# An LSTM's output gate turned by two matmuls with 64 stationary columns each instead of one with 128

## The chip, the cores and the metric

One Trainium2 chip, all 8 of its cores. Each core runs the same program on its own 4 of the 32 sequences (only the first stage also reads the others'). The metric is the device time in microseconds of the slowest core; the figure for a kernel is the median of its runs.

## What is computed

The reference is an audio tower: a convolution over 5 frames with a batch norm, one attention block, and an LSTM-like layer. The time of nearly the whole kernel is in the last one, which is a recurrence over 496 steps. At each step one of S = 4 "modules" (sets of weights) is chosen per sequence from the last state, and only its gates are used:

```python
def _lstm_activate(gates, c):
    i, f, g, o = jnp.split(gates, 4, axis=-1)
    c_new = jax.nn.sigmoid(f) * c + jax.nn.sigmoid(i) * jnp.tanh(g)
    h_new = jax.nn.sigmoid(o) * jnp.tanh(c_new)
    return (h_new, c_new)

def step(carry, x_t):
    h, c = carry
    sel_in = jnp.concatenate([h, c, x_t], axis=-1)
    logits = sel_in @ W_sel.T + b_sel
    onehot = jax.nn.one_hot(jnp.argmax(logits, axis=-1), Sx, dtype=x_t.dtype)
    g_all = jnp.einsum('bi,sgi->bsg', x_t, W_ih) + jnp.einsum('bh,sgh->bsg', h, W_hh) + b_ih + b_hh
    g = jnp.einsum('bsg,bs->bg', g_all, onehot)
    h2, c2 = _lstm_activate(g, c)
    return ((h2, c2), h2)
```

The hidden size is 128, a core has 4 sequences, and all matmuls that matter here are in float32.

## The kernel before, in words

Convolution, attention and the second layer norm fill the first 290 us. Then the recurrence starts; it is a loop `for t in range(T)` with T = 496, written out by hand for four engines that hand work to each other through semaphores. Nothing in a step can be done before the state h of the step before is there, except the parts of the gates that come from the bias and the input x, which `prepare` adds for the next group of four steps.

A step on TensorE, in the order of its program:

- `c_logits` (line 1051) adds the cell state's part to the scores of the four modules. It waits for ScalarE's copy `cs` (semaphore s_cc). Each module has a block of 32 columns of the array and 32 partitions of PSUM of its own (8 to 32 stationary columns are used).
- `state_part` (line 1037) for the bank g_lf (scores and forget gate) and then for g_ig (input and cell gates), and `state_part_o` (line 1044) for g_o. They wait for h (s_h). They too use blocks of 32 columns.
- `prepare` (lines 999 to 1013): bias or input parts of the next group.
- The *turn*. The activated gates stand with sequences and modules on the partitions and with the 128 channels, as two halves of 64, in the free dimension. A turn multiplies them by the 0/0.5 matrix `sel`, which picks each sequence's module, and brings them to channels on the partitions. The function `turn` does this for the cell state with a half in each matmul: 64 stationary columns, output to partitions 0 to 63 or 64 to 127, 4 moving columns. It is called for `vv` (forget part) and for `uu` (input part); both accumulate in chosen_c(t), 4 columns of the bank g_lf. Behind the second one s_hc is raised.
- The turn of the output gate (line 1101): `to`, all 128 channels, as stationary operand of one matmul, 4 moving columns, to chosen_o(t) in the bank g_o. It waits for s_to, and raises s_hin.
- `cr` (line 1106): the new cell state for all rows, from `c2` with 128 stationary columns (`picked`) and 64 moving ones. It waits for s_c2, and VectorE reads it in the next step.

TensorE executes a float32 matmul as two passes, so each shows in the trace as two weight loads (LDWEIGHTS) and two MATMULs.

ScalarE: `over` and `tf` from g_lf, `tig` from g_ig, `to` from g_o, then, when s_hc is raised, `tc` (line 1128, tanh of the new cell state, raises s_hin) and the copy `cs` (line 1129). VectorE: `sel`, `vv`, `uu` (line 1155), `c2` (line 1160), and `hs` (line 1163), which multiplies chosen_o by tc and writes h. It waits until both s_hin signals of the step are there:

```python
dve.wait_ge(s_hin, 2 * (t + 1))
nc.vector.scalar_tensor_tensor(seq_slots(hs, t + 1, 1)[:, 0, :], chosen_o(t), 0.5, tc[:, :], ALU.add, ALU.mult).then_inc(s_h, 1)
```

GpSimd adds h to the residual for 32 steps at a time, and SyncE stores it.

Of the kernel before, what the change touches and what calls it, by code (L numbers as in the profile page):

```python
# [34 lines left out]
HF = C // 2  # L35
# [19 lines left out]
ROW = 2 * B  # L55
# [8 lines left out]
def audio_tower(nc, x, tok_w, tok_v, attn_w, attn_b, w_ih, w_hh, w_choice, b_ih, b_hh, b_choice, consts, out):  # L64
# [9 lines left out]
    with stack:  # L74
        def sb(name, shape, dt=f32, on=stack):
            return on.enter_context(nc.sbuf_tensor(name, shape, dt))
# [4 lines left out]
        def sem(name):  # L81
            return stack.enter_context(nc.semaphore(name))
# [13 lines left out]
        def const(k):  # L96
            return kc[:, COLS[k]:COLS[k] + WIDTHS[k]]
# [833 lines left out]
        with ExitStack() as p:  # L931
# [7 lines left out]
            tig, tf, to = sb("tig", [C, 2 * HF], on=p), sb("tf", [C, HF], on=p), sb("to", [C, C], on=p)  # L939
# [13 lines left out]
            s_hin = sem("chosen_o_and_c_tanh_ready")  # L953
# [9 lines left out]
            def chosen_c(t):  # L963
                at = HF + S + B * (t % GROUP)
                return g_lf[t // GROUP % 2][:, at:at + B]

            def chosen_o(t):
                return g_o[t // GROUP % 2][:, C + B * (t % GROUP):C + B * (t % GROUP + 1)]
# [23 lines left out]
            def _(pe):  # L992
# [23 lines left out]
                def prepare(k, stage):  # L1016
                    ig, lf, o = g_ig[k % 2], g_lf[k % 2], g_o[k % 2]
                    if stage == 0:
                        bias_part(ig, IG)
                        bias_part(lf, LF)  # L1020
                        bias_part(o, O)
                    if stage == 1:
                        x_part(ig, IG, k, 0)
                        x_part(lf, LF, k, 0)
                    if stage == 2:
                        x_part(ig, IG, k, 1)
                        x_part(lf, LF, k, 1)
                    if stage == 3:
                        x_part_o(o, k)


                def state_part(bank, t, cols):
                    n, m = cols.stop - cols.start, ROW * (t % GROUP + 1)
                    for half in range(2):
                        at = WIN * (t // GROUP) + 1 - half
                        for s in range(S):
                            last = nc.tensor.matmul(bank[32 * s:32 * s + m, 0:n], hs[:, at:at + m], wh[:, s, half_cols(cols, half)],  # L1037
                                                    start=False, stop=True, skip_group_check=True)
                    return last

                def state_part_o(bank, t):
                    at, m = WIN * (t // GROUP) + 1, ROW * (t % GROUP + 1)
                    for s in range(S):
                        last = nc.tensor.matmul(bank[32 * s:32 * s + m, 0:C], hs[:, at:at + m], wh[:, s, W_O],  # L1044
                                                start=False, stop=True, skip_group_check=True)
                    return last

                def c_logits(t):
                    at, m = WIN * (t // GROUP), ROW * (t % GROUP + 1)
                    for s in range(S):  # L1050
                        nc.tensor.matmul(g_lf[t // GROUP % 2][32 * s:32 * s + m, 0:S], cs[:, at:at + m], wc[:, s, :],  # L1051
                                         start=False, stop=False, skip_group_check=True)


                def turn(bank, stat, which):
                    for half in range(2):
                        last = nc.tensor.matmul(bank[HF * half:HF * (half + 1), :], stat[:, :], which[:, half:ROW:2],  # L1057
                                                start=False, stop=True, skip_group_check=True)
                    return last

                pe.wait_ge(s_sc, SCALED)
                pe.wait_ge(s_bz, BIAS_STEPS)
                pe.wait_ge(s_pl, 1)
# [7 lines left out]
                for t in range(T):  # L1071
                    k, tt = divmod(t, GROUP)
                    ig, lf, o = g_ig[k % 2], g_lf[k % 2], g_o[k % 2]
                    if t:

                        pe.wait_ge(s_cc, t)
                        c_logits(t)

                        pe.wait_ge(s_h, t)
                        state_part(lf, t, LF).then_inc(s_f, 1)  # L1080
                        state_part(ig, t, IG).then_inc(s_ig, 1)
                        state_part_o(o, t).then_inc(s_o, 1)
                    else:
                        nc.tensor.matmul(cr[:, 0:HF], hs[:, 0:C], hs[:, 0:HF], start=True, stop=True).then_inc(s_ig, 1)  # L1084
                    if k + 1 < GROUPS:
                        prepare(k + 1, tt)

                    nxt = (tt + 1) % GROUP
                    picked = sel[tt] if t else const(K_SEL0)
                    which = picked[:, ROW * nxt:ROW * (nxt + 1)]  # L1090

                    if t:
                        pe.wait_ge(s_sel, t)
                        pe.wait_ge(s_v, t)
                        turn(chosen_c(t), vv, which)

                    pe.wait_ge(s_u, t + 1)
                    turn(chosen_c(t), uu, which).then_inc(s_hc, 1)

                    pe.wait_ge(s_to, t + 1)  # L1100
                    nc.tensor.matmul(chosen_o(t), to[:, :], which[:, 0:ROW:2], start=False, stop=True, skip_group_check=True).then_inc(s_hin, 1)  # L1101
                    if t + 1 < T:
                        if t:

                            pe.wait_ge(s_c2, t)
                        nc.tensor.matmul(cr[:, 0:HF], picked[:, :], (c2 if t else uu)[:, :], start=True, stop=True).then_inc(s_crep, 1)  # L1106
# [155 lines left out]
```

## Time and profile before

| | us |
|---|---|
| median of 3 runs | 1485.98 |
| lowest and highest | 1484.75, 1509.91 |
| the profiled execution's own time | 1489.55 |
| its span (first to last instruction, slowest core, core 7) | 1487.7 |
| spans of the 8 cores | 1476.8 to 1487.7 |

The profiled execution's own time is 1.85 us more than the span of its slowest core. In the timelines a row is a run of like instructions: its start, the time from the first one's start to the last one's end, the engine and the line. PE is TensorE's matmul, PEld its weight load, DVE is VectorE, ACT is ScalarE. Durations of PE rows contain a modelled end, and a run of four of them overlaps; what can be relied on are their starts, and the start of the instruction on another engine that waited for them.

### The profile page before, as it was taken

Reading aid. Unit: us, or ns where it says so; the run is one execution under the profiler, and the core shown is the slowest. Engines: PE = TensorE matmul, PEld = TensorE weight load, DVE = VectorE, ACT = ScalarE, POOL = GpSimd, SP = SyncE. Lnnn points to the kernel's source line nnn. Section 1 sums busy time; section 2 is a strip of 40 time slices with the busy share of each in tenths; the row PEclk is TensorE's granted clock in tenths of the full one; section 3 lists DMA queues with packets and bytes.
Section 4 is the critical chain, followed back from the end, with each engine's and each line's share of the span. In section 5 each row is a group of like instructions: output and inputs, shape, how many; then the busy total and the mean of one; then the engine's idle time right before and its main releaser. Section 6 shows DMA issues by size and latency. Waiting matters only on the chain.

```text
span 1487.7 us, 82984 instructions; the slowest of 8 cores (1476.8 to 1487.7 us)
## 1 busy us (share of the span) xinstructions
PE 1464.7 (98%) x37340; PEld 1204.3 (81%) x37340; DVE 634.6 (43%) x2783; ACT 713.2 (48%) x3750; POOL 67.1 (5%) x172
## 2 busy tenths in 40 slices
PE   8989999999999999999999999999999999999999
PEld 3345666688888888888888888888888888888887
DVE  1247776344444443344444444344344443433443
ACT  2245777444444444444444444444444444444443
POOL 4013111000000000000000000000000000000000
PEclk9999999999999999999999999999999999999998
DMA  9216330000000000000000000000000000000000
GB/s 222 83 22 62 43 43 2 2 4 6 4 6 4 6 4 4 6 4 5 4 6 4 6 4 6 4 6 4 6 4 6 4 6 4 6 4 6 4 6 4
DMA packets 13534, 23.75 MB, mean 16 GB/s; under 512 B 2284, under 2 KB 10620, under 8 KB 12924
## 3 DMA queue, kind: packets, MB, share of 16 engines
q1 hardware_dynamic: 13180, 18.44, 7.0%
q8 instruction: 294, 4.82, 1.3%
q14 instruction: 60, 0.49, 0.1%
HBM read 11.32 MB, written 1.02 MB: 8 GB/s over the span
## 4 chain that ended last, share of the span: by engine, by line
issue 75%; PE 5%; POOL 1%; POOLq 0%; DVE 0%; ACT 0%; DVEq 0%
PE g_lf L1057 1%; PE g_ig L1037 1%; PE g_o L1101 1%; POOL ob L988 1%; PE cr L1106 1%; PE g_lf L1037 1%; PE g_o L1044 0%; PE g_lf L1051 0%; PE g_ig L1006 0%; PE fill L995 0%; PE g_lf L1006 0%; PE g_o L1013 0%; PE g_ig L999 0%; PE g_o L999 0%; POOLq L931 0%
## 5 line engine op out<-in xcount | busy, mean ns | idle before, releaser
L1037 PE MATMUL g_ig<-wh,hs 128*16 128x128 f32 (+3 forms) x7920 | 311.9, 275 | 0.0
L1144 DVE TENSOR_SCALAR sel<-kc,behind 128x32 f32<-128x32 f32 x495 | 119.7, 242 | 428.7 <-ACT over L1117 428.7
L1117 ACT ACTIVATE over<-g_lf 128x4 f32<-128x4 f32 x495 | 86.7, 175 | 392.1 <-PE g_lf L1037 392.1
L1037 PE MATMUL g_lf<-wh,hs 128*16 128x68 f32 (+3 forms) x7920 | 210.5, 224 | 0.0
L1106 PE MATMUL cr<-c,sel 128*128 128x64 f32 x988 | 205.6, 290 | 0.0
L1044 PE MATMUL g_o<-wh,hs 128*16 128x128 f32 (+3 forms) x3960 | 201.4, 275 | 0.0
L1037 PEld LDWEIGHTS g_ig<-wh,hs 128*16 128x16 f32 (+3 forms) x7920 | 199.4, 101 | 0.9
L1101 PE MATMUL g_o<-sel,to 128*128 128x4 f32 x990 | 191.6, 264 | 0.0
L1128 ACT ACTIVATE tc<-g_lf 128x4 f32<-128x4 f32 x496 | 86.9, 175 | 214.4 <-PE g_lf L1057 214.4
L1163 DVE SCALAR_TENSOR_TENSOR hs<-g_o,tc 128x4 f32<-128x4 f32 x496 | 80.9, 163 | 220.9 <-PE g_o L1101 220.9
L1057 PEld LDWEIGHTS g_lf<-sel,vv 128*64 128x64 f32 x1980 | 106.8, 136 | 68.4 <-DVE sel L1144 30.8
L1121 ACT ACTIVATE tig<-g_ig 128x128 f32<-128x128 f32 x496 | 138.0, 278 | 36.4 <-PE cr L1084 4.7
L1101 PEld LDWEIGHTS g_o<-sel,to 128*128 128x128 f32 x990 | 148.1, 189 | 8.6
L1106 PEld LDWEIGHTS cr<-c,sel 128*128 128x128 f32 x988 | 150.8, 193 | 0.0
L1057 PE MATMUL g_lf<-sel,vv 128*64 128x4 f32 x1980 | 143.4, 207 | 1.5 <-issue 0.3
L1057 PE MATMUL g_lf<-sel,uu 128*64 128x4 f32 x1980 | 142.0, 210 | 0.0
L1125 ACT ACTIVATE to<-g_o 128x128 f32<-128x128 f32 x496 | 138.1, 278 | 1.2
L1155 DVE SCALAR_TENSOR_TENSOR uu<-tig 128x64 f32<-128x64 f32 x496 | 111.9, 226 | 50.2 <-ACT tig L1121 10.0
L1037 PEld LDWEIGHTS g_lf<-wh,hs 128*16 128x16 f32 (+3 forms) x7920 | 129.4, 100 | 0.1
L1160 DVE TENSOR_TENSOR c<-uu,vv 128x64 f32<-128x64 f32 x494 | 111.1, 225 | 17.0
L1044 PEld LDWEIGHTS g_o<-wh,hs 128*16 128x16 f32 (+3 forms) x3960 | 114.7, 101 | 0.7
L1051 PE MATMUL g_lf<-wc,cs 128*16 128x4 f32 (+3 forms) x3960 | 114.1, 176 | 0.0
(157 smaller groups left out, 1935.2 us busy)
## 6 DMA issues: line engine op xcount, KB each, us to landing
X<-x_dram SPq DMA_DIRECT2D x31, 250.0 KB, 10.6
q_stack<-parts SPq DMA_DIRECT2D x24, 124.0 KB, 5.0
k_stack<-parts SPq DMA_DIRECT2D x24, 124.0 KB, 6.8
wx<-w_ih_dram SPq DMA_DIRECT2D x1, 1040.0 KB
wh<-w_hh_dram SPq DMA_DIRECT2D x1, 1040.0 KB
out_dram<-ob SPq DMA_DIRECT2D x15, 64.0 KB, 1.6
kc<-consts_dram SPq DMA_DIRECT2D x1, 338.0 KB, 17.6
aw<-attn_w_dram SPq DMA_DIRECT2D x1, 256.0 KB, 17.5
```

The costliest lines, as they stand in the source:

```text
L1037: last = nc.tensor.matmul(bank[32 * s:32 * s + m, 0:n], hs[:, at:at + m], wh[:, s, half_cols(cols, half)], start=False, stop=True, skip_gr ...
L1044: last = nc.tensor.matmul(bank[32 * s:32 * s + m, 0:C], hs[:, at:at + m], wh[:, s, W_O], start=False, stop=True, skip_group_check=True)
L1051: nc.tensor.matmul(g_lf[t // GROUP % 2][32 * s:32 * s + m, 0:S], cs[:, at:at + m], wc[:, s, :], start=False, stop=False, skip_group_check= ...
L1057: last = nc.tensor.matmul(bank[HF * half:HF * (half + 1), :], stat[:, :], which[:, half:ROW:2], start=False, stop=True, skip_group_check=True)
L1101: nc.tensor.matmul(chosen_o(t), to[:, :], which[:, 0:ROW:2], start=False, stop=True, skip_group_check=True).then_inc(s_hin, 1)
L1106: nc.tensor.matmul(cr[:, 0:HF], picked[:, :], (c2 if t else uu)[:, :], start=True, stop=True).then_inc(s_crep, 1)
L1121: nc.scalar.activation(tig[:, :], ig[:, 0:2 * HF], ACT.Tanh).then_inc(s_tig, 1)
L1125: nc.scalar.activation(to[:, :], o[:, 0:C], ACT.Tanh).then_inc(s_to, 1)
L1128: nc.scalar.activation(tc[:, :], chosen_c(t), ACT.Tanh).then_inc(s_hin, 1)
L1144: nc.vector.tensor_scalar(sel[tt][:, :].rearrange("p (s w) -> p s w", s=S)[:, :, ROW * nxt:ROW * (nxt + 1)], const(K_PICK)[:, ROW * tt:ROW ...
L1155: nc.vector.scalar_tensor_tensor(uu[:, :], tig[:, 0:HF], 1.0, tig[:, HF:2 * HF], ALU.add, ALU.mult).then_inc(s_u, 1)
L1160: nc.vector.tensor_tensor(c2[:, :], uu[:, :], vv[:, :], ALU.add).then_inc(s_c2, 1)
```

## The change

The output gate's turn becomes a function, `turn_o`, in the form of `turn`: two matmuls, each with a half of the channels (64 stationary columns) and an output of 64 partitions, in place of one with 128. Both halves read the same 4 moving columns, every second one of `which`. The semaphore s_hin is raised behind the second one.

```diff
+                def turn_o(bank, which):
+                    for half in range(2):
+                        last = nc.tensor.matmul(bank[HF * half:HF * (half + 1), :], to[:, HF * half:HF * (half + 1)], which[:, 0:ROW:2],
+                                                start=False, stop=True, skip_group_check=True)
+                    return last
+
...
                     pe.wait_ge(s_to, t + 1)
-                    nc.tensor.matmul(chosen_o(t), to[:, :], which[:, 0:ROW:2], start=False, stop=True, skip_group_check=True).then_inc(s_hin, 1)
+                    turn_o(chosen_o(t), which).then_inc(s_hin, 1)
```

On TensorE, from a step's vv turn to the scores of the next step, there stands before (a row is the line, the output and inputs, stationary x moving columns, and the count of like matmuls):

```order
L1057 MATMUL g_lf<-sel,vv 64x4 x2
L1057 MATMUL g_lf<-sel,uu 64x4 x2
L1101 MATMUL g_o<-sel,to 128x4
L1106 MATMUL cr<-c,sel 128x64
L1051 MATMUL g_lf<-wc,cs 24x4 x4
```

At the same place of the changed kernel's program on TensorE (line numbers shifted by 6 behind the new function):

```order
L1057 MATMUL g_lf<-sel,vv 64x4 x2
L1057 MATMUL g_lf<-sel,uu 64x4 x2
L1063 MATMUL g_o<-sel,to 64x4 x2
L1112 MATMUL cr<-c,sel 128x64
L1051 MATMUL g_lf<-wc,cs 24x4 x4
```

No instruction changed its place. One matmul with 128 stationary columns became two with 64, so that the last of the turns now has the form of the two ahead of it, and the next matmul of another form is `cr`.

## Rows read from the trace of the kernel before

**Rows 1.** The page: busy time of each engine, its share of the span and its instructions.

```profile
PE 1464.7 (98%) x37340; PEld 1204.3 (81%) x37340; DVE 634.6 (43%) x2783; ACT 713.2 (48%) x3750; POOL 67.1 (5%) x172
```

**Rows 2.** The spans and granted TensorE clock of two cores.

```profile
core 2: 1476.8 us, clock 0.997
...
core 7: 1487.7 us, clock 0.985
```

**Rows 3.** The output tiles' last operation of each step (core 7, 290 to 1486 us).

```profile
L1163 DVE SCALAR_TENSOR_TENSOR hs<-g_o,tc x496: 161/163/164, 289.9 to 1485.1; 128x4 f32<-128x4 f32 x166
```

**Rows 4.** Who waited for whom, 290 to 1486 us: us in total, times, longest.

```profile
DVE hs L1163 <- PE g_o L1101: 220.9, 496, 1.2
ACT tc L1128 <- PE g_lf L1057: 213.9, 495, 0.9
```

**Rows 5.** Groups by line and form, 290 to 1486 us: busy us, mean ns, idle before.

```profile
L1101 PE MATMUL g_o<-sel,to 128*128 128x4 f32 x990 | 191.6, 264 | 0.0
...
L1101 PEld LDWEIGHTS g_o<-sel,to 128*128 128x128 f32 x990 | 148.1, 189 | 8.6
...
L1057 PE MATMUL g_lf<-sel,uu 128*64 128x4 f32 x1980 | 142.0, 210 | 0.0
...
L1057 PEld LDWEIGHTS g_lf<-sel,uu 128*64 128x64 f32 x1980 | 99.3, 136 | 4.8
```

**Rows 6.** Timeline of one step: start us, us, engine line op [idle before <-releaser].

```profile
704.07 0.28 ACT L1121 ACTIVATE tig<-g_ig 128x128 f32<-128x128 f32 x1
...
704.29 0.28 ACT L1125 ACTIVATE to<-g_o 128x128 f32<-128x128 f32 x1
704.38 0.23 DVE L1155 SCALAR_TENSOR_TENSOR uu<-tig 128x64 f32<-128x64 f32 x1
...
704.64 0.22 DVE L1160 TENSOR_TENSOR c<-uu,vv 128x64 f32<-128x64 f32 x1
704.66 0.20 PEld L1057 LDWEIGHTS g_lf<-sel,uu 128*64 128x64 f32 x4
704.66 0.28 PE L1057 MATMUL g_lf<-sel,uu 128*64 128x4 f32 x4
704.88 0.30 PEld L1101 LDWEIGHTS g_o<-sel,to 128*128 128x128 f32 x2
...
704.99 0.17 ACT L1128 ACTIVATE tc<-g_lf 128x4 f32<-128x4 f32 x1 [0.43 <-PE g_lf L1057]
705.06 0.17 ACT L1129 ACTIVATE cs<-g_lf 128x8 f32<-128x8 f32 x1
705.09 0.30 PEld L1106 LDWEIGHTS cr<-c,sel 128*128 128x128 f32 x2
...
705.30 0.16 DVE L1163 SCALAR_TENSOR_TENSOR hs<-g_o,tc 128x4 f32<-128x4 f32 x1 [0.43 <-PE g_o L1101]
705.46 0.14 PEld L1051 LDWEIGHTS g_lf<-wc,cs 128*24 128x24 f32 x8
...
705.51 0.27 PEld L1037 LDWEIGHTS g_lf<-wh,hs 128*24 128x24 f32 x16
```

**Rows 7.** Timeline, 704.89 to 704.94 us: what runs there.

```profile
704.74 0.20 PE L1057 MATMUL g_lf<-sel,uu 128*64 128x4 f32 x2
```

**Rows 8.** Timeline of 705.43 to 705.46 us: what runs there.

```profile
705.26 0.28 PE L1106 MATMUL cr<-c,sel 128*128 128x64 f32 x1
```

**Rows 9.** Timeline of a step in which the vv turn came late.

```profile
852.87 0.22 DVE L1160 TENSOR_TENSOR c<-uu,vv 128x64 f32<-128x64 f32 x1
852.99 0.20 PEld L1057 LDWEIGHTS g_lf<-sel,vv 128*64 128x64 f32 x4 [0.59 <-DVE sel L1144]
...
853.10 0.20 PEld L1057 LDWEIGHTS g_lf<-sel,uu 128*64 128x64 f32 x4
...
853.32 0.30 PEld L1101 LDWEIGHTS g_o<-sel,to 128*128 128x128 f32 x2
```

**Rows 10.** Timeline, 853.34 to 853.39 us: what runs there.

```profile
853.19 0.21 PE L1057 MATMUL g_lf<-sel,uu 128*64 128x4 f32 x2
```

## The prediction

> **What bounds the kernel now.** I read the busy times first, and they mislead: PE is busy 98% of the span [rows 1], but with modelled ends and overlapping passes that only says that TensorE always has something open. The last line of each step tells more: `hs` runs 496 times, from 289.9 to 1485.1 us [rows 3], so 495 steps take 1195.2 us, 2.41 us each, 80% of the span of 1487.7 us. It is one chain, step after step, and whatever a step's chain gains or loses counts 495 times. Next, the list of waits for that stretch: VectorE's `hs` waits 496 times, and all of that wait, 220.9 us, is put down to the output gate's turn, not to ScalarE's `tc`, although it needs both [rows 4]. The step must be read in its timeline [rows 6], to see how much later the one comes than the other.
>
> In that step `tc` runs from 704.99 for 0.17, to 705.16. A VectorE instruction that follows ScalarE starts 0.03 after its end: `tig` ends at 704.07 + 0.28 = 704.35 and `uu` starts at 704.38 [rows 6]. So by `tc` alone `hs` could start at 705.19 to 705.20. It starts at 705.30: the turn of the output gate is 0.10 late. Behind it the chain goes on without a pause: `hs` ends at 705.46, and the first load of the state part starts at 705.51, 0.05 later [rows 6], as `uu` (ended 704.61) has its own load at 704.66.
>
> TensorE has a second path to the same place, which must be read with it: turn, `cr`, `c_logits`, state part, all in its own order. The first load of `c_logits` is at 705.46 and that of the state part 0.05 behind [rows 6]. `c_logits` only waits for `cs`, which ended at 705.06 + 0.17 = 705.23, so it is not waiting for a signal: it starts 0.20 after the last MATMUL of `cr` (705.26) [rows 8]. Both paths arrive together at 705.51. A change that moves only one of them gives nothing; this is the point on which the sum hangs.
>
> **What a change of form costs on TensorE.** The last two MATMULs of the uu turn start at 704.74 [rows 7], and the output gate's first load, whose signal (`to` ended at 704.29 + 0.28 = 704.57) was long there, at 704.88 [rows 6]: 0.14 later, though the uu turn's loads were issued by 704.72. Another step shows what no change of form costs. There the vv turn came late and the uu turn was ready (its VectorE instruction had ended by 852.87): the uu loads start 0.11 after the vv loads, 852.99 to 853.10, and after its last MATMULs (853.19) [rows 10] the 128-column load again comes 0.13 later, at 853.32 [rows 9]. So going from 64 columns at a time to 128 TensorE waits 0.13 to 0.14 behind the last MATMUL, and between two turns of 64 columns it waits not at all: four loads and four MATMULs follow the last four every 0.11. In the same sense, the rows of the whole stretch show an idle time of 8.6 us ahead of 990 loads of the output gate against 4.8 ahead of 1980 of uu [rows 5], small both, since a load's row covers most of the wait.
>
> **The change, part by part.** Per step it removes two passes with 128 columns and adds four with 64.
>
> - Start of the turn. It no longer changes form, so its first load comes 0.11 after that of the uu turn, at 704.66 + 0.11 = 704.77 in place of 704.88. Its signal (704.57, and 0.05 behind it) covers that.
> - The turn itself. By rows 9 and 10 the last MATMUL of such a turn starts 0.09 after its first load (853.10 to 853.19), so at 704.86, and lasts 0.20: ended at 705.06. Before, the same was 705.26, since `hs` started at 705.30 and the uu turn's end (704.94) and `tc`'s start (704.99) differ as much.
> - `hs`. It has the turn's signal at about 705.10 and now starts by `tc`, at 705.20 in place of 705.30: 0.10 gained, and not more, since `tc` hangs on the uu turn, which the change doesn't touch.
> - `cr`. The change of form is now here. Its first load comes 0.13 behind the turn's last MATMUL: 704.86 + 0.13 = 704.99 in place of 705.09, also 0.10. Its other input, `c2`, ended at 704.64 + 0.22 = 704.86, and 0.05 later TensorE has its signal: 0.08 to spare. Everything behind it is as before, so `c_logits` loads at 705.36 in place of 705.46; its signal is there from 705.23 + 0.05 = 705.28, so 0.08 to spare too.
> - State part. By `hs` 705.20 + 0.16 + 0.05 = 705.41; by `c_logits` 705.36 + 0.05 = 705.41. It was 705.51: 0.10 gained on both paths, with nothing to spare on the second one.
> - From there to the next uu turn nothing is touched, and all of it hangs on the state part, so it shifts as a whole. `cr` is read by `vv` only well into the next step.
> - Two more loads and MATMULs to issue per step: loads of a turn start up to four within 0.06 (0.20 for the row less 0.14 for one) [rows 5, 6], already in the above. The final store and the 290 us ahead of the loop aren't touched.
>
> The sum: 495 x 0.10 = 49.5 us. Against the profiled execution, that is a span of 1487.7 - 49.5 = 1438.2, a step of 2.31 us, and with the 1.85 us around it 1440.0. The median of the runs lies 3.6 under that execution (1485.98 against 1489.55), so I forecast 1436.5. The bounds of the unknown part, where exactly the new turn's loads and `cr`'s stand, from these rows: starts are read to 0.01, ten of them in a chain leave 0.09 to 0.11, 45 to 54 us. More than 0.11 is excluded by `tc`; less is possible, since the path over `cr` has no slack, and any 0.01 by which the new turn takes longer than a uu turn costs 5 us of the gain, down to zero and below.
>
> The clock widens it on the low side. Core 2 had a granted clock of 0.997 and a span of 1476.8, core 7 0.985 and 1487.7 [rows 2]: up to 10.9 us hang on stretches at 1.2 in place of 2.4 GHz. A step with shorter gaps may have fewer of them, or as many elsewhere.
>
> **Rivals.**
>
> 1. *The four loads go one after another: no gain.* With 64 columns a load of its own takes half as long as one of 128: the latter are 0.11 apart (0.30 for two, 0.19 for one) [rows 5, 6], so four halves in a row need the same 0.22 as two whole ones. The turn's first load would be at 704.77, the fourth at 704.77 + 3 x 0.055 = 704.94, its MATMUL by 704.97, `cr` at 705.10 as before. `hs` would come 0.10 earlier and the state part would still wait for `c_logits`: 1486, between 1480 and 1491. Against it: the uu turn's four loads start within 0.06 [rows 6], as pairs, and nothing but the tile read sets the new turn apart. The Trainium skill, "TensorE: Matmul & The Clock Gate", section "The mechanism", speaks for it: a weight load overlaps running matmuls only where it is in another group of rows, and here all loads use all 128 rows. By that rule the time would be this rival's, 1486; the uu turn's loads, of the same rows and 0.06 apart, speak against the rule.
> 2. *Slower: each change of the addressed half is paid for.* If TensorE waited ahead of the new turn as it does now (the other bank, another moving pattern), its halves went in a row, and `cr` paid the wait a second time: first load 704.88, fourth 705.04, last MATMUL 705.07, `cr` at 705.07 + 0.13 = 705.20, 0.11 late, and all of it would reach the state part: 495 x 0.11 = 54, 1540. It decides from 0.06 per step (30 us, 2%). Against it: vv to uu in the step at 853 us, where two turns follow 0.11 apart, though they share a bank. The Trainium skill's "TensorEngine Tiling (Array Packing)", section "Key Properties", has it that a new tiling mode drains the engine and a new tile alone does not, and the rows at 704 and 853 agree with that (0.13 and none).
> 3. *Half of it.* `hs` is set by `tc`, but `cr` follows the new turn by more than 0.13, because of its moving operand or the two halves' ends: 0.05 per step, 25 us, 1461. Nothing speaks for it but that both paths end within 0.01 of each other.
>
> That the change isn't made as written is excluded by the order of TensorE's program, in which the new form stands at each step.
>
> **How the numbers follow.** The forecast has 0.84, the half gain 0.05, no gain 0.07, slower 0.04. The range is 1426 to 1465: the low end is the forecast less the 10.9 us of the clock, the high end a gain of 0.04 per step, 20 us; it leaves out the two last cases and a part of the half gain. A measurement of this kernel can tell about 2%, 30 us, from no change. Faster by more than that needs 0.06 per step: the forecast and a little over half of the half gain, 0.87. Within 2%: no gain, the rest of the half gain and a little of the slower case, 0.10. Slower 0.03.
>
> **What would show it.** In the profile of the changed kernel `hs` should wait for ScalarE's `tc` and not for TensorE; `hs` starts 0.03 after `tc`'s end, 0.54 after the uu turn's first load (705.30 - 704.66 = 0.64 before); the new turn's loads come 0.11 after the uu turn's and `cr`'s 0.33 after them (0.43 before); the step is 2.31 us. Wrong would be: `hs` at its earlier place, but the state part more than 0.05 behind it, for then `c_logits` holds it (rivals 1 and 3, told apart by whether the turn's four loads spread over 0.06 or 0.17); or a wait of 0.13 still ahead of the new turn (rival 2).

## The result, and the profile after

The changed kernel takes 1447.11 us (median of 4 runs, 1445.74 to 1452.76); its ratio to the kernel before, run on the same chip, is 0.9742, 95% interval 0.9729 to 0.9754. On the 1485.98 us of before that is 38 us faster, where 49.5 were forecast. Two of the four runs of the kernel before (1508.0 and 1509.91 us) fell into a slower state of the chip, in which some of the cores run at a lower clock, and every ratio here is formed without such runs. The range (1426 to 1465) holds the result, the point (1436.5) doesn't: some 11 us are missing.

The step is as forecast. This is the timeline of a step in the profile after (core 4), the part that answers to [rows 6]:

```profile
701.18 0.20 PEld L1057 LDWEIGHTS g_lf<-sel,uu 128*64 128x64 f32 x4
...
701.29 0.20 PEld L1063 LDWEIGHTS g_o<-sel,to 128*64 128x64 f32 x4
...
701.51 0.30 PEld L1112 LDWEIGHTS cr<-c,sel 128*128 128x128 f32 x2
701.52 0.17 ACT L1134 ACTIVATE tc<-g_lf 128x4 f32<-128x4 f32 x1 [0.43 <-PE g_lf L1057]
...
701.72 0.16 DVE L1169 SCALAR_TENSOR_TENSOR hs<-g_o,tc 128x4 f32<-128x4 f32 x1 [0.33 <-ACT tc L1134]
701.88 0.14 PEld L1051 LDWEIGHTS g_lf<-wc,cs 128*24 128x24 f32 x8
...
701.94 0.26 PEld L1037 LDWEIGHTS g_lf<-wh,hs 128*24 128x24 f32 x16
```

Counted from the first uu load: the new turn comes 0.11 after it (0.22 before), `cr` 0.33 (0.43), `tc` 0.34 (0.33, untouched), `hs` 0.54 (0.64), `c_logits` 0.70 (0.80), the state part 0.76 (0.85). `hs` now names ScalarE as its releaser. The same for all steps (core 4), answering to [rows 3, 4]:

```profile
L1169 DVE SCALAR_TENSOR_TENSOR hs<-g_o,tc x496: 161/163/164, 290.0 to 1443.6; 128x4 f32<-128x4 f32 x166
its engine sat idle before it (us, times) until:
  ACT tc L1134: 168.5, 491
  PE g_o L1063: 3.6, 5
```

But read the two ends: 495 steps from 290.0 to 1443.6 are 2.33 us each, not 2.31 or less. The steps that the timeline shows are shorter than the mean. Five of 496 times `hs` still waited for the turn, for 0.7 us each. Taking the starts of all `hs` from the trace, I formed for each of the four stages of `prepare` the median step, and call *excess* the loop's time less the sum of these medians. Before, core 7: medians 2.375 to 2.408, sum of the 495 steps 1182.7, excess 12.6 (all cores 2.5 to 12.6). After, core 4: medians 2.275 to 2.300, sum 1132.1, excess 21.5 (all cores 14.4 to 21.9). So the chain did give 1182.7 - 1132.1 = 50.6 us, and 9 of them were spent elsewhere; the two slowest cores' spans differ by 1487.7 - 1446.1 = 41.6. Less of the excess is the clock's than before:

```profile
core 2: 1445.4 us, clock 0.998
...
core 4: 1446.1 us, clock 0.994
...
core 6: 1438.3 us, clock 0.997
```

Core 2 has the highest of these clocks and almost the longest span, the reverse of [rows 2]. What it lost shows in its timeline, for instance here:

```profile
393.18 0.20 PEld L1057 LDWEIGHTS g_lf<-sel,uu 128*64 128x64 f32 x4
...
393.29 0.20 PEld L1063 LDWEIGHTS g_o<-sel,to 128*64 128x64 f32 x2
...
394.46 0.19 PEld L1063 LDWEIGHTS g_o<-sel,to 128*64 128x64 f32 x2 [0.97 <-issue]
```

In the middle of a turn, between its first two loads and its last two, the next load is 1.06 us late, and it waits for nothing that the profile shows ("issue"). Such gaps stand on all the matmul lines of a step (of core 2's, some 16 on L1037, 8 on L1057, 6 on L1051, 3 on L1063). Counted in the trace of core 2 in TensorE's own order, with the few semaphore instructions between its loads and MATMULs, those over 0.15 us came at instruction 7093, 7349, 11189, 11445, 12213 and so on: all but 2 of 46 at the same remainder when divided by 256 (on the seven other cores, all but one of 287). Between the gap that ended at 389.42 and this one the stretches of core 2 show 128 MATMULs and 128 loads (columns: us; busy us and count of PE, PEld, DVE, ACT, POOL; PEclk, DMA share, GB/s):

```profile
389.42:394.46 5.04, 4.16 (x128) 3.53 (x128) 1.80 (x9) 2.23 (x14) 0.00 (x0) 1.00 0.02 3
390.60:391.60 1.00, 1.00 (x18) 0.83 (x15) 0.61 (x3) 0.45 (x3) 0.00 (x0) 1.00 0.00 0
391.60:393.10 1.50, 1.50 (x69) 1.40 (x68) 0.57 (x4) 0.88 (x5) 0.00 (x0) 1.00 0.06 11
393.10:394.40 1.30, 0.47 (x10) 0.39 (x10) 0.25 (x2) 0.24 (x2) 0.00 (x0) 1.00 0.00 0
```

and the DMA queues of the page after show what moved in between:

```profile
q8 instruction: 302, 4.95, 1.4%
```

302 packets of 4.95 MB are 16.4 KB each. In the stretch from 391.60 one of them runs (1.5 us at 11 GB/s is 16.5 KB), nothing ahead of it and nothing behind it, and TensorE goes on at 394.46, 1.4 after it. The other gaps agree: on each of the 8 cores the middle one of them ends 1.39 to 1.49 after the end of the last such packet, and none of a core's 283 places that lie 256 instructions apart was passed less than 1.18 after one.

The steps can be told apart by this, which divides the excess of each core. In the profile after, 211 or 212 of a core's 495 steps contain no such place, and together they have an excess of 0.3 to 0.6 us. One to three steps on four of the cores hold a stretch at the lower clock, with 0.8 to 2.1 us. All the rest, 13.9 to 21.5 us, lies in the 281 to 283 steps with a boundary of 256 instructions in them. On the slowest cores:

| | steps with a stretch at the lower clock | other steps with a boundary | steps without | excess |
|---|---|---|---|---|
| before, core 7 | 10.7 (10 steps) | 1.7 | 0.1 | 12.6 |
| after, core 4 | 1.3 (1 step) | 19.6 | 0.6 | 21.5 |

That is the theory to test: TensorE's instructions come in blocks of 256, and a block that isn't there yet stops it, wherever in the step it is.

### The profile page after: what moved, and what is told of

The parts are those of the page before. It is cut to its first block, busy times and chain, and to the rows that moved or that the text cites. A ratio compares the mean times of both kernels' runs of the same rounds, so it can differ in the third digit from the quotient of the medians.

```text
span 1446.1 us, 84962 instructions; the slowest of 8 cores (1438.3 to 1446.1 us)
## 1 busy us (share of the span) xinstructions
PE 1416.3 (98%) x38326; PEld 1150.9 (80%) x38332; DVE 634.9 (44%) x2783; ACT 710.9 (49%) x3750; POOL 67.3 (5%) x172
## 3 DMA queue, kind: packets, MB, share of 16 engines
q8 instruction: 302, 4.95, 1.4%
## 4 chain that ended last, share of the span: by engine, by line
issue 74%; PE 5%; POOL 1%; POOLq 0%; DVE 0%; ACT 0%; DVEq 0%
PE g_ig L1037 1%; PE g_lf L1057 1%; PE cr L1112 1%; POOL ob L988 1%; PE g_lf L1037 1%; PE g_o L1044 0%; PE g_lf L1051 0%; PE g_ig L1006 0%; PE g_o L1063 0%; PE fill L995 0%; PE g_lf L1006 0%; PE g_o L1013 0%; PE g_ig L999 0%; PE g_o L999 0%; POOLq L931 0%
## 5 line engine op out<-in xcount | busy, mean ns | idle before, releaser
L1037 PE MATMUL g_ig<-wh,hs 128*16 128x128 f32 (+3 forms) x7920 | 315.6, 273 | 0.3 <-issue 0.2
L1037 PE MATMUL g_lf<-wh,hs 128*16 128x68 f32 (+3 forms) x7920 | 216.0, 224 | 1.7 <-issue 1.3
L1112 PE MATMUL cr<-c,sel 128*128 128x64 f32 x988 | 215.0, 299 | 1.3 <-issue 1.2
L1044 PE MATMUL g_o<-wh,hs 128*16 128x128 f32 (+3 forms) x3960 | 205.2, 273 | 0.0
L1037 PEld LDWEIGHTS g_ig<-wh,hs 128*16 128x16 f32 (+3 forms) x7920 | 201.2, 100 | 3.9 <-issue 2.9
L1057 PEld LDWEIGHTS g_lf<-sel,vv 128*64 128x64 f32 x1980 | 106.0, 135 | 67.6 <-DVE sel L1150 29.7
L1112 PEld LDWEIGHTS cr<-c,sel 128*128 128x128 f32 x988 | 147.0, 187 | 10.2 <-issue 1.4
L1057 PE MATMUL g_lf<-sel,vv 128*64 128x4 f32 x1980 | 142.5, 206 | 1.8 <-DVE vv L1156 0.9
L1057 PE MATMUL g_lf<-sel,uu 128*64 128x4 f32 x1980 | 141.4, 209 | 0.0
L1037 PEld LDWEIGHTS g_lf<-wh,hs 128*16 128x16 f32 (+3 forms) x7920 | 130.3, 100 | 4.7 <-issue 3.9
L1063 PE MATMUL g_o<-sel,to 128*64 128x4 f32 x1980 | 132.4, 199 | 1.5 <-issue 1.5
L1044 PEld LDWEIGHTS g_o<-wh,hs 128*16 128x16 f32 (+3 forms) x3960 | 118.7, 100 | 0.6
L1051 PE MATMUL g_lf<-wc,cs 128*16 128x4 f32 (+3 forms) x3960 | 114.7, 175 | 0.1
L1124 ACT ACTIVATE tf<-g_lf 128x64 f32<-128x64 f32 x495 | 107.0, 216 | 0.0
```

The lines of the kernel that those rows point to most:

```text
L1124: nc.scalar.activation(tf[:, :], lf[:, S:S + HF], ACT.Tanh).then_inc(s_tf, 1)
```

## The experiments

Three theories stood for the missing 11 us, named in the expectations S (supply of instructions), F (the new form) and C (the clock). "A block lasts" is 256 divided by the TensorE instructions of a step, times the step: 141.5 per step before, 145.5 after (four more: two loads, two MATMULs). In the table: the time's ratio to the kernel before with its interval, the excess and the gaps over 0.15 us (those by which the start of an instruction came later than nine in ten of the same kind), smallest and largest of the 8 cores' profiles. Where a kernel left work out, its section says so.

| kernel | instr. per step | block us | ratio | excess us | gaps |
|---|---|---|---|---|---|
| before | 141.5 | 4.32 | 1 | 2.5 to 12.6 | 2 to 6 |
| x_as_fill | 127 | 4.61 | 0.9593 (0.9577 to 0.9610) | 0.0 to 0.3 | 0 |
| xo_as_fill | 142 | 4.12 | 0.9673 (0.9641 to 0.9705) | 7.5 to 12.9 | 15 to 24 |
| after | 145.5 | 4.02 | 0.9742 (0.9729 to 0.9754) | 14.4 to 21.9 | 30 to 49 |
| after_again | 145.5 | 4.02 | 0.9723 (0.9684 to 0.9763) | 11.7 to 17.9 | 24 to 44 |
| swap | 145.5 | 4.02 | 0.9769 (0.9724 to 0.9814) | 14.2 to 18.4 | 31 to 41 |
| after_cr_halves | 149.5 | 3.92 | 0.9821 (0.9762 to 0.9881) | 19.6 to 27.4 | 48 to 62 |
| after_fill4 | 153.5 | 3.81 | none | 21.2 to 27.9 | 46 to 67 |
| before_fill4 | 149.5 | 4.09 | 0.9999 (0.9987 to 1.0011) | 5.3 to 9.2 | 5 to 17 |
| before_fill8 | 157.5 | 3.88 | 1.0096 (1.0077 to 1.0116) | 9.5 to 21.6 | 20 to 40 |
| before_cr_halves | 145.5 | 4.20 | 1.0084 (1.0060 to 1.0108) | 9.2 to 27.2 | 2 to 9 |
| two_forms | 147.5 | 4.32 | 1.0536 (1.0503 to 1.0570) | 31.2 to 37.3 | 2 to 6 |

(The block's duration is worked out with the median steps; the kernels named before_ have the chain of 2.39 us, two_forms 2.49, the others 2.29.)

**after_again**, the changed kernel as yardstick.

> The changed kernel itself, as the yardstick for the others on the same chip. Theory S (supply): most steps are 0.10 us shorter, as forecast, but TensorE's instructions arrive in blocks of 256, and with 4 more per step and shorter steps it runs out of them at some block boundaries; of the 49.5 us about 11 are lost there. Theory F (form): the missing 11 us lie in the new turn or at cr, where the 64-column form sometimes takes longer. Theory C (clock): they lie in stretches at the lower clock. All expect 1446 to 1450 us here, ratio 0.974; S expects stalls of 0.1 to 1 us in some 40 to 60 places per core, all at the same position in a block of 256 instructions, on any line.

1446.27 us. As expected, and the loss is there again.

**no_x_parts**

```diff
                 def prepare(k, stage):
...
-                    if stage == 1:
-                        x_part(ig, IG, k, 0)
-                        x_part(lf, LF, k, 0)
-                    if stage == 2:
-                        x_part(ig, IG, k, 1)
-                        x_part(lf, LF, k, 1)
-                    if stage == 3:
-                        x_part_o(o, k)
```

> The changed kernel without the input's parts of the gates (x_part and x_part_o are left out of prepare; on average 20 of 145 TensorE instructions per step, none of them on the chain of the step). S: a block of 256 then lasts about 4.6 us in place of 4.0, the stalls go, and the time falls by 13 to 18 us to about 1431 (ratio 0.963). F: the turns are as before, so the loss stays, 1447. C: less work for TensorE, if anything more time at the lower clock, 1447 or above.

2007.09 us, ratio 1.3491 (1.3422 to 1.3559): none of the three had this, C only in sign. Two cores of its profile:

```profile
core 0: 2005.4 us, clock 0.570
...
core 3: 1932.0 us, clock 0.610
```

With the input's parts gone TensorE had, in three of four steps, nothing to do between the state part and the turns. The granted clock of core 0 is 0.50, the lower level of 1.2 GHz, in every stretch of the loop; the median step rose to between 3.37 and 3.65 us. The gaps are gone (0 on core 0), but that tells nothing, since a block now lasts longer for another reason. The test had to be made again with TensorE kept as busy.

**x_as_fill**

```diff
-                    if stage == 1:
-                        x_part(ig, IG, k, 0)
-                        x_part(lf, LF, k, 0)
-                    if stage == 2:
-                        x_part(ig, IG, k, 1)
-                        x_part(lf, LF, k, 1)
-                    if stage == 3:
-                        x_part_o(o, k)
+                    if stage in (1, 2):
+                        keep_clock(512)
+                    if stage == 3:
+                        keep_clock(256)
```

> The changed kernel without the input's parts of the gates (left out of the result), but with one bf16 matmul of zeros in their place, 512 moving columns in stages 1 and 2, 256 in stage 3, so that TensorE streams about as long as before at 18.5 instructions per step fewer (127). S: a block lasts 4.6 us, hardly a stall, median steps as in the changed kernel, 12 to 18 us faster than it: 1429 to 1435, at a granted clock above 0.99. F: 1447. C: if zeros or fewer rows count less for the clock, it falls as without x parts.

1425.0 us, 4 to 10 less than even S expected. The clock stayed up, and all of the cores ran the loop in the sum of their median steps, to 0.3 us:

```profile
core 4: 1423.1 us, clock 0.996
core 5: 1421.4 us, clock 0.997
```

```profile
L1165 DVE SCALAR_TENSOR_TENSOR hs<-g_o,tc x496: 161/161/164, 288.6 to 1420.6; 128x4 f32<-128x4 f32 x166
its engine sat idle before it (us, times) until:
  ACT tc L1130: 166.1, 496
```

(1420.6 - 288.6) / 495 = 2.287 us per step, the median step of the changed kernel, now for every step, and `hs` waits for `tc` in 496 of 496. The new turn is the same as in the changed kernel, so F falls: its form costs nothing beyond what the forecast had.

**xo_as_fill**

```diff
                     if stage == 3:
-                        x_part_o(o, k)
+                        keep_clock(256)
```

> The changed kernel with only the output gate's input part (x_part_o, left out of the result) replaced by one bf16 matmul of zeros with 256 moving columns: 142 TensorE instructions per step, as many as the kernel before (141.5), at the changed kernel's chain of 2.29 us. A block lasts 4.13 us. S: on the line between 127 instructions (no stall) and 145.5 (26 to 46 stalls per core): 8 to 25 stalls, 1432 to 1441. If it is the form of the input parts that costs, and not their number, it would be as the changed kernel, 1446.

15 to 24 gaps, as expected; by its ratio 0.9673 x 1485.3 = 1437, within the expected 1432 to 1441. With this the chain of 2.29 us has been run at five counts of instructions, 127, 142, 145.5, 149.5 and 153.5, and excess and gaps rise with the first four of them; the last one stands beside the fourth.

**swap**

```diff
-                    if stage == 2:
+                    if stage == 3:
                         x_part(ig, IG, k, 1)
                         x_part(lf, LF, k, 1)
-                    if stage == 3:
+                    if stage == 2:
                         x_part_o(o, k)
```

> The changed kernel with prepare's stages 2 and 3 exchanged: the two steps with 32 extra instructions (x parts of two banks) no longer follow one another, the count per four steps is the same. S: the densest stretch of 256 instructions gets longer by some 0.1 to 0.2 us, fewer stalls, 3 to 8 us faster than the changed kernel: 1439 to 1444. F and C: no difference, 1447.

A miss for S, which expected 1439 to 1444: the ratio is 0.9769 against 0.9723 for the changed kernel beside it, their intervals overlap, the profiled executions took 1444.88 and 1445.35 us, and there are as many gaps. Whether the dense steps follow one another made no difference that can be seen.

**after_cr_halves**

```diff
-                        nc.tensor.matmul(cr[:, 0:HF], picked[:, :], (c2 if t else uu)[:, :], start=True, stop=True).then_inc(s_crep, 1)
+                        for part in range(2):
+                            last = nc.tensor.matmul(cr[HF * part:HF * (part + 1), 0:HF], picked[:, HF * part:HF * (part + 1)], (c2 if t else uu)[:, :],
+                                                    start=True, stop=True, skip_group_check=True)
+                        last.then_inc(s_crep, 1)
```

> The changed kernel with cr, too, in two matmuls with 64 stationary columns: no change of form between the turns and cr, 4 more TensorE instructions per step. By the prediction's two paths, cr's first load comes 0.11 after the new turn's in place of 0.22, c_logits about 0.1 us earlier, and the median step stays at 2.29, since hs and the state part go by tc. S: with 149.5 instructions per step in 2.29 us more stalls than in the changed kernel, 12 to 20 us slower: 1459 to 1467. F: 1447 or, if the loss was at the change of form ahead of cr, about 1436.

By its ratio 0.9821 x 1485.8 = 1459, at the lower end of what S had; its profiled execution took 1454.58 us, 9 more than that of after_again, where 12 to 20 were expected. Its timeline (core 2) tests the two paths:

```profile
701.04 0.20 PEld L1063 LDWEIGHTS g_o<-sel,to 128*64 128x64 f32 x4
...
701.19 0.20 PEld L1113 LDWEIGHTS cr<-c,sel 128*64 128x64 f32 x4
...
701.47 0.16 DVE L1172 SCALAR_TENSOR_TENSOR hs<-g_o,tc 128x4 f32<-128x4 f32 x1 [0.34 <-ACT tc L1137]
701.56 0.14 PEld L1051 LDWEIGHTS g_lf<-wc,cs 128*24 128x24 f32 x8 [0.17 <-ACT cs L1138]
...
701.69 0.26 PEld L1037 LDWEIGHTS g_lf<-wh,hs 128*24 128x24 f32 x16
```

Without the change of form `cr` comes 0.15 after the turn in place of 0.22, `c_logits` starts 0.13 ahead of the state part in place of 0.06 and even waits for `cs`, and nothing is gained: the state part still starts 0.06 after `hs` ends, and the median steps are those of the changed kernel. Taking time off the path over `cr` alone gives nothing, as `hs` holds the state part at the same place, and the 4 instructions more cost their gaps.

**after_fill4**, **before_fill4** and **before_fill8**, with 4 or 8 in the range:

```diff
                     if k + 1 < GROUPS:
                         prepare(k + 1, tt)
 
+                    for i in range(4):
+                        nc.tensor.matmul(fill[32 * (i % 4):32 * (i % 4) + 32, 0:4], busy[:, 0:32], busy[:, 0:4],
+                                         start=True, stop=True, skip_group_check=True)
```

> The kernel before, with four small matmuls per step added behind prepare (bf16, zeros, 32 stationary and 4 moving columns, into the unused bank fill): 8 TensorE instructions more per step, 149.5 in place of 141.5, at a place where TensorE has about 0.05 us to spare, so the chain of the step is not touched. A block of 256 instructions then lasts 4.09 us in place of 4.32 (the changed kernel: 4.03, and cr in halves too: 3.92). S: median steps unchanged at 2.39, but 15 to 35 stalls per core at one position in the block, 5 to 15 us slower, 1491 to 1501. F and C: the turns are those of before, 1486, no stalls.

> The same with eight small matmuls, 16 instructions more per step (157.5; a block lasts 3.88 us). S: stalls at more than 60 boundaries, 25 to 50 us slower than the kernel before, 1511 to 1536. F and C: 1486 to 1490.

> The changed kernel with four small matmuls more per step behind prepare (8 instructions, 153.5 per step, a block lasts 3.82 us). S: more than 60 stalls per core, 15 to 35 us slower than the changed kernel, 1461 to 1481, median steps still 2.29. Without S: 1446.

The direction is right, the sizes are not. before_fill4 is as fast as before, with 5 to 17 gaps where 15 to 35 were expected; before_fill8 loses 1.0% (14 us) where 25 to 50 us were expected. after_fill4 has no ratio; its profiled execution took 1453.3 us, that of after_again 1445.35, so 8 us more where 15 to 35 were expected. A gap that costs the chain something needs more than the mean duration of a block: before_fill8 at 3.88 us has fewer gaps than the changed kernel at 4.02. What else enters, the rows don't say; the added instructions stand in a stretch where TensorE may be late without cost, which may be part of it; no run tests that.

**before_cr_halves**, the edit of after_cr_halves in the kernel before.

> The kernel before (output gate in one matmul of 128) with cr alone in two matmuls of 64 stationary columns: TensorE's form changes from 64 to 128 and back to 64. By the prediction's reading the output gate's turn and so hs are untouched (hs waits for the turn, starts 0.13 after tc), cr's first load comes 0.1 later than before since a change of form now stands ahead of it, but it takes less, so the state part moves by less than 0.05; 4 instructions more per step. 1486 to 1500, in no case faster: the gain belongs to the form of the output gate's turn alone. If on the contrary every change of form ahead of c_logits were what counted, it would be faster.

Ratio 1.0084. The median steps are those of before within 0.01 (2.375 to 2.400), and `hs` still waits for the turn and starts 0.14 after `tc`'s end, as before (core 2):

```profile
701.78 0.17 ACT L1131 ACTIVATE tc<-g_lf 128x4 f32<-128x4 f32 x1 [0.42 <-PE g_lf L1057]
...
702.09 0.16 DVE L1166 SCALAR_TENSOR_TENSOR hs<-g_o,tc 128x4 f32<-128x4 f32 x1 [0.43 <-PE g_o L1101]
```

`cr` comes 0.10 later, as expected, and takes as much less, so this form change alone moves nothing: the gain belongs to the form of the turn. The 8 tenths of a per cent go with the clock: its slowest core has 0.975, and 25.8 of that core's 27.2 us of excess lie in 23 steps that hold a stretch at the lower clock.

**two_forms**

```diff
                     pe.wait_ge(s_to, t + 1)
+                    keep_clock(4)
                     turn_o(chosen_o(t), which).then_inc(s_hin, 1)
```

> The changed kernel with one small matmul of 128 stationary columns (bf16, zeros, 4 moving columns) between the uu turn and the output gate's turn, so that TensorE changes form twice more per step. By the prediction's price for a change of form (0.13 each) the new turn's first load comes about 0.35 to 0.4 after the uu turn's in place of 0.11, cr's and c_logits' 0.25 later, and since the path over cr has no slack all of it reaches the step: about 2.54 us, 495 x 0.25 = 124 us, 1560 to 1580; stalls of supply go, as a block lasts 4.4 us, which takes some 15 off: 1545 to 1565. If a change of form were free there (rival 2's opposite), it would cost less than 10 us.

By its ratio 1.0536 x 1485.3 = 1565, at the end of the expected 1545 to 1565. A step (core 5):

```profile
701.75 0.20 PEld L1057 LDWEIGHTS g_lf<-sel,uu 128*64 128x64 f32 x4
...
701.97 0.10 PEld L995 LDWEIGHTS fill<-busy 128*128 128x128 bf16 x1
...
702.08 0.20 PEld L1063 LDWEIGHTS g_o<-sel,to 128*64 128x64 f32 x4
...
702.29 0.30 PEld L1113 LDWEIGHTS cr<-c,sel 128*128 128x128 f32 x2
...
702.41 0.16 DVE L1170 SCALAR_TENSOR_TENSOR hs<-g_o,tc 128x4 f32<-128x4 f32 x1 [0.45 <-PE g_o L1063]
...
702.66 0.14 PEld L1051 LDWEIGHTS g_lf<-wc,cs 128*24 128x24 f32 x8
...
702.71 0.27 PEld L1037 LDWEIGHTS g_lf<-wh,hs 128*24 128x24 f32 x16
```

The new turn comes 0.33 after the uu turn (0.11 in the changed kernel), and the state part 0.96 (0.76): two changes of form more, with the small matmul between them, cost 0.20, less than the 0.25 expected, and all of it reaches the step (median steps +0.204, 101 us of the sum). It does so over `cr`: `hs` comes only 0.12 later (0.66 after the uu turn, 0.54 in the changed kernel), `c_logits` 0.21 (0.91 and 0.70). The rest of the way to 1565 goes with the clock: granted 0.968 to 0.975, and 30 to 36 us of each core's excess in the 30 to 38 steps that hold a stretch at the lower level.

## Why the prediction was right or wrong

- *What bounds the kernel* (one chain, two paths that meet at the state part): right. The new step has every start where the forecast put it, within 0.01, and in 491 of 496 steps `hs` waits for `tc`. That neither path has slack is borne out from both sides: 0.07 taken off the path over `cr` (`c_logits` 0.63 after the uu turn in place of 0.70) shortens no step (after_cr_halves), 0.2 put on it reaches the step whole (two_forms).
- *The changes of form*: right. The wait ahead of the output gate's turn is gone (0.22 to 0.11 after the uu turn) and now stands ahead of `cr` (0.22 after the turn's first load); two_forms shows by addition that a small matmul of another form in between costs 0.20, its own time included. The Trainium skill, "TensorEngine Tiling (Array Packing)", section "Key Properties", says that a changed tiling mode drains the engine and a changed tile doesn't; the traces agree (0.20 for that matmul with its two changes, no wait between turns).
- *Four loads in 0.06*, and with it rival 1: the new turn's row is 0.20 for four loads of 0.14 each, so they started within 0.06. The rule of the Trainium skill's "TensorE: Matmul & The Clock Gate", section "The mechanism", that a load overlaps running matmuls only in another group of rows, would have given no gain; all these loads use all rows, and the measurement decides against it here. Rivals 2 and 3 fall with the same rows.
- *The sum*: 495 x 0.10 = 49.5 by the forecast, 50.6 by the medians. Right.
- *The step that failed* is the one on the two more loads and MATMULs per step, costed at nothing beyond their time to issue ("already in the above"). They have a second price: the stream of instructions. The changed kernel's excess is 14.4 to 21.9 us where x_as_fill, with the same chain and 18.5 instructions fewer, has 0.0 to 0.3, and takes 1425 us; and within the changed kernel's own profile all but 0.3 to 2.7 us of each core's excess lie in the steps with a boundary of 256 instructions. On the slowest cores this price is 19.6 us against 1.7 before. Both halves of the edit raise the demand, 4 instructions more per step and a step 0.10 shorter, and bring a block from 4.32 to 4.02 us. With the chain of 2.29 us and as many instructions as before (xo_as_fill, 142) there are still 15 to 24 gaps, so the shorter step alone brings about half of them. From the page this could have been asked ahead: [rows 1] has 37340 loads and as many MATMULs, some 75,000 instructions in a span of 1488 us, most of them in the loop.
- *The clock*: the low side of the range was for it, and it did go that way: steps with a stretch at the lower clock hold 10.7 us of excess on the slowest core before and 1.3 on that after. So the result is 50.6 us by the chain and 9.4 by the clock, less 17.9 for the supply of instructions and 0.5 in the other steps: 41.6 on the slowest cores.
- *The range*: that it holds the result is in part luck. Its upper side was left for a turn that gains less, and the turn gained all; what used it up was the supply, which the forecast didn't have, and half of that was made good by the clock.

What stays open: why a block comes late. The trace shows its packet at 391.6 and TensorE going on 1.4 us after the packet's end, but not what starts the packet. Nor does this lag cover all cases: of the kernel before's 2 to 6 gaps, none over 0.4 us, most end 2 us or more after a packet's end. And nothing was found that keeps the shorter step and saves instructions without leaving work out, so the 20 us down to 1425 stay a bound, not a kernel; the bound itself leaves out the input's part of the gates.

## What to carry to other kernels

Where a small matmul stands between others of 64 stationary columns, splitting it into two halves of the same form can be faster than one of 128, since the engine neither waits for a change of form nor loads the halves one after another; but follow all paths to the next meeting point, as the gain is that of the slowest. When a loop is written out and TensorE issues some 60 instructions per microsecond, price instructions, not only their time: here 59 per microsecond (256 in 4.32 us) brought 2 to 6 gaps per core, and 64 (in 4.02) 24 to 49. Gaps put down to "issue" that lie multiples of 256 instructions apart are the sign, and shortening the chain makes them more. And when work is taken away to find its cost, look at the granted clock first: here leaving out work took the kernel from 1446 to 2007 us.

## What the runs showed of the hardware that was not expected

- TensorE stopped for 0.15 to over 1 us at boundaries 256 of its instructions apart, with an instruction packet of 16.4 KB ahead of each: 30 to 49 times per core in the changed kernel at 4.02 us per 256, 2 to 6 times at 4.32, none at 4.61. The mean duration doesn't settle it alone: before_fill8 has 20 to 40 at 3.88. Steps without such a boundary lost 0.3 to 0.6 us in all.
- Leaving out 20 of 145.5 instructions per step, all of them off the chain, took the granted clock from between 0.994 and 0.998 to between 0.57 and 0.61, though on core 0 the profile has PE busy in all of the 1210 us from 290 to 1500, at 0.50. One bf16 matmul of zeros with 256 or 512 columns in their place, in three of four steps, left it at 0.996 to 0.997.
- The granted clock also differs between kernels that do nearly the same work: 0.968 to 0.975 in two_forms, 0.975 to 0.992 in before_cr_halves, 0.985 to 0.997 before, 0.994 to 0.998 after. Why, no run tests.
